# Queries' projection in the split form of three 128-column products, the mask kept once, the ring of normed rows halved

## The edit

From the second tile on the queries are computed in the split form: per block of `W_q` three fp32r products of 128 columns accumulate in one place of the bank (24 products a tile where there were 8 fp32 ones). The first tile keeps the fp32 form. `W_q` is loaded into what later is `o_T`, and VectorE splits it once, behind the last norming of the input. Two new buffers of fp32r hold the parts; room for them comes from the mask, now [128, 128] and broadcast over four blocks, and from the ring of normed rows, now of four tiles.

```diff
-XN = 2 * IT
+XN = IT
...
-        mask = sb("mask", [P, W])
+        mask = sb("mask", [P, P])
...
-        Wq = sb("Wq", [P, H * DK])
...
-        Wk_hi, Wv_hi = [sb(n, [P, H * DK], F32R) for n in ("Wk_hi", "Wv_hi")]
+        Wk_hi, Wv_hi, Wq_hi, Wq_lo = [sb(n, [P, H * DK], F32R) for n in ("Wk_hi", "Wv_hi", "Wq_hi", "Wq_lo")]
...
-        xn_in = [xn[:, IT * g:IT * g + IT, :] for g in range(2)] + \
-                [b_T[:, g * W:(g + 1) * W].rearrange("p (k d) -> p k d", k=IT) for g in range(2)]
+        xn_in = [t[:, g * W:(g + 1) * W].rearrange("p (k d) -> p k d", k=IT) for t in (w_tok, b_T) for g in range(2)]
+
+        Wq = o_T
...
+                def split_projection(job):
+
+                    bank_free(s, job)
+                    for i in range(4):
+                        p = 4 * int(job[-1]) + i
+                        out_part, w = bank[bank_of(job)][:, i * P:(i + 1) * P], slice(p * P, (p + 1) * P)
+                        pe.matmul(out_part, Wq_hi[:, w], xt_hi[:, now], start=True, stop=False, skip_group_check=True)
+                        pe.matmul(out_part, Wq_hi[:, w], xt_lo[:, now], start=False, stop=False, skip_group_check=True)
+                        ins = pe.matmul(out_part, Wq_lo[:, w], xt_hi[:, now], start=False, stop=True,
+                                        skip_group_check=True)
+                    done(job, ins)
...
-                    pe.wait_ge(xT_ready, 1 if s < IT else NI)
                     if first:
+                        pe.wait_ge(xT_ready, 1)
                         pe.wait_ge(wq_in, 16)
-                    projection("q0", Wq)
+                        projection("q0", Wq)
+                    else:
+                        pe.wait_ge(xt_split_ready, s + 1)
+                        if s == 1:
+                            pe.wait_ge(Wq_split_ready, 1)
+                        split_projection("q0")
...
-                    projection("q1", Wq)
+                    if first:
+                        projection("q1", Wq)
+                    else:
+                        split_projection("q1")
...
+                if s == 1:
+                    act.wait_ge(Wq_split_ready, 1)
                 if not first:
                     copy("o0", o_T[:, 0:W])
...
             normalise(NI - 1)
+            dve.wait_ge(wq_in, 16)
+            weight_split(Wq, Wq_hi, Wq_lo[:], Wq_split_ready)
...
-                    dve.tensor_tensor(dst, bank[bank_of(job)][:], mask[:], ALU.mult)\
+                    four = [v.rearrange("p (h t) -> p h t", t=P) for v in (dst, bank[bank_of(job)][:])]
+                    dve.tensor_tensor(four[0], four[1], mask[:].unsqueeze(1).to_broadcast([P, W // P, P]), ALU.mult)\
                        .then_inc(drained[bank_of(job)], 1)
...
-        "mask": np.tile(later, (1, IT)),
+        "mask": later,
```

More of the change, by code:

```diff
@@ L401, in sandwich @@
         kv_step, Wk_split_ready, Wv_split_ready = sem("kv_step"), sem("Wk_split_ready"), sem("Wv_split_ready")
+        Wq_split_ready = sem("Wq_split_ready")
         xt_hi_ready, xt_split_ready = sem("xt_hi_ready"), sem("xt_split_ready")
@@ L522, in _ @@
             sp.dma_start(ident[:], a["ident"]).then_inc(ident_in, 16)
-            sp.dma_start(Wq[:], a["W_q"]).then_inc(wq_in, 16)
+            sp.dma_start(Wq, a["W_q"]).then_inc(wq_in, 16)
             sp.dma_start(Wk, a["W_k"]).then_inc(wk_in, 16)
```

## The computation

```python
def _hla(x, W_q, W_k, W_v, W_o):
    q = (x @ W_q).reshape(b, t, H, DK).transpose(1, 0, 2, 3)
    k = (x @ W_k).reshape(b, t, H, DK).transpose(1, 0, 2, 3)
    v = (x @ W_v).reshape(b, t, H, DV).transpose(1, 0, 2, 3)
    def step(carry, qkv):
        S_K, C_QV, G = carry
        k_C = jnp.einsum('bhk,bhkv->bhv', k_t, C_QV)
        G = G + k_t[..., :, None] * k_C[..., None, :]
        S_K = S_K + k_t[..., :, None] * k_t[..., None, :]
        C_QV = C_QV + q_t[..., :, None] * v_t[..., None, :]
        S_C = jnp.einsum('bhkj,bhjv->bhkv', S_K, C_QV)
        o_t = jnp.einsum('bhk,bhkv->bhv', q_t, S_C - G)
...
x = x + _layernorm(_L0_attn_ref(_layernorm(x, axis=-1), ...), axis=-1)
x = x + _layernorm(_L0_ffn_ref(_layernorm(x, axis=-1), ...), axis=-1)
x = x + _layernorm(_L1_attn_ref(_layernorm(x, axis=-1), ...), axis=-1)
x = x + _layernorm(_L1_ffn_ref(_layernorm(x, axis=-1), ...), axis=-1)
```

## The kernel as it stood

| | |
|---|---|
| time, median of 3 runs | 733.27 us (732.72 to 736.45) |
| the profiled execution | 734.63 us, span 732.8 us, mean granted TensorE clock 0.951 |
| PE (TensorE matmul) busy | 638.3 us, 87% |
| PEld (TensorE weight load) busy | 566.8 us, 77% |
| DVE (VectorE) | 509.6 us, 70% |
| ACT (ScalarE) | 353.5 us, 48% |
| POOL (GpSimd) | 326.8 us, 45% |
| L896, the queries' products, PE | 256 records, 34.3 us busy, 289 ns each, 0.7 us idle before |
| L906, one of the three products of keys and values | 64 records, 25.6 us busy, 401 ns each |

### One profiled run, no edit

How to read it: one execution, slowest core, us unless ns; L and a number is a source line. 1 busy time by engine, 2 the same in 40 slices (tenths; PEclk the granted TensorE clock), 3 DMA queues, 4 the chain that set the end, 5 groups by cost and what they waited for, 6 DMA issues and landing times. The chain is left out here.

```text
span 732.8 us, 18073 instructions
## 1 busy us (share of the span) xinstructions
PE 638.3 (87%) x6992; PEld 566.8 (77%) x6992; DVE 509.6 (70%) x1360; ACT 353.5 (48%) x817; POOL 326.8 (45%) x328
## 2 busy tenths in 40 slices
PE   4998999999999999999999999999995795535994
PEld 3897898899788978897989788978894783424773
DVE  6577476287658765877577667766775779956886
ACT  3532434562646374647454645465454245432441
POOL 3144001260377047614771566157516726632763
PEclk9999899999999999999999999999999797865998
DMA  8400000341045004401350124023501503301000
GB/s 304 141 16 17 2 1 16 89 102 30 15 119 114 18 26 109 121 12 26 108 130 1 47 88 131 2 47 89 131 2 47 215 1 87 144 1 59 0 30 29
DMA packets 35129, 48.86 MB, mean 67 GB/s; under 512 B 3810, under 2 KB 16740, under 8 KB 34660
## 3 DMA queue, kind: packets, MB, share of 16 engines
q1 hardware_dynamic: 35044, 47.71, 23.1%
HBM read 42.20 MB, written 1.31 MB: 59 GB/s over the span
## 5 line engine op out<-in xcount | busy, mean ns | idle before, releaser
L1353 ACT ACTIVATE arena<-bank 128x512 f32<-128x512 f32 x222 | 123.3, 594 | 92.3 <-PE bank L907 43.4
L1468 ACT ACTIVATE arena<-bank 128x256 f32<-128x256 f32 x160 | 61.5, 384 | 127.9 <-PE bank L1138 127.9
L1136 PE MATMUL bank<-arena_r,weights_r 128*128 128x256 f32 x320 | 98.7, 309 | 11.3 <-DVE arena L1855 9.9
L1887 DVE TENSOR_TENSOR arena<-bank,mask 128x512 f32<-128x512 f32 x128 | 79.7, 682 | 24.7 <-PE bank L930 19.9
L1855 DVE TENSOR_TENSOR arena<-bank,arena 128x256 f32<-128x256 f32 x160 | 66.6, 423 | 39.0 <-ACT arena L1468 38.0
L1138 PE MATMUL bank<-arena_r,weights_r 128*128 128x256 f32 x320 | 91.6, 286 | 0.0
L1137 PE MATMUL bank<-arena_r,weights_r 128*128 128x256 f32 x320 | 91.6, 286 | 0.0
L1071 PE MATMUL bank<-w2T,arena 128*128 128x128 f32 x640 | 86.0, 278 | 0.2
L1071 PEld LDWEIGHTS bank<-w2T,arena 128*128 128x128 f32 x640 | 79.1, 193 | 1.2 <-DVE arena L1855 0.9
L1693 DVE TENSOR_TENSOR_SCAN hs<-bank,state,drive 128x256 f32<-128x256 f32 x96 | 66.5, 734 | 10.1 <-ACT bank L1297 7.8
L1136 PEld LDWEIGHTS bank<-arena_r,weights_r 128*128 128x128 f32 x320 | 62.3, 195 | 14.4 <-DVE arena L1855 12.6
(11 more groups left out here) (214 smaller groups left out, 1406.6 us busy)
## 6 DMA issues: line engine op xcount, KB each, us to landing
bc_ring<-bc_rows SPq DMA_DIRECT2D x48, 512.0 KB, 4.9
arena<-bc_rows SPq DMA_DIRECT2D x16, 512.0 KB, 10.0
arena<-arena SPq DMA_DIRECT2D x32, 128.0 KB, 5.1
x<-x_dram SPq DMA_DIRECT2D x4, 256.0 KB, 7.3
weights<-w1T_dram SPq DMA_DIRECT2D x1, 1024.0 KB, 5.6
weights<-w3T_dram SPq DMA_DIRECT2D x1, 1024.0 KB, 7.8
w2T<-w2T_dram SPq DMA_DIRECT2D x1, 1024.0 KB, 10.1
arena<-W_dram SPq DMA_DIRECT2D x4, 256.0 KB, 2.8
```

What stands on the lines that cost most here:

```text
L1136: pe.matmul(ab, w_hi[:, e, part_m], xg_hi, start=True, stop=False)
L1353: act.activation(dst, bank[bank_of(job)][:], ACT.Copy).then_inc(drained[bank_of(job)], 1)
L1468: act.activation(sil[:, m, :], bank[2 * m][:, 0:G], ACT.Silu).then_inc(sil_ready, 1)
L1887: dve.tensor_tensor(dst, bank[bank_of(job)][:], mask[:], ALU.mult)\
```

## A guess before measuring

The prediction took TensorE, 87% busy, to bound the kernel. It summed 14.0 us for products plus 2 for the split minus 2.5 taken up, about +13.5 us, to 746.8 us, 8 times in 10 between 738 and 755.

## Measured

The edit cost 2.2% of the run time.

The changed kernel took 750.36 us (median of 4, 748.25 to 753.22) against 734.01 us of the kernel before on the same chips: a ratio of 1.0219, 95% interval 1.0191 to 1.0247. It is slower by about 16 us; 746.8 us had been forecast, between 738 and 755.

The account below looks back on a forecast made before the run.

Parts of the forecast that it names:

- A short fp32r product costs its load, not its moving columns: Queries' projection on TensorE: each of 24 fp32r products of 128 columns comes at the load's pace, 0.113 us, not about 0.06 us.
- The size of that term: Queries' projection: 24 loads taking 2.71 us replace 16 taking 1.78 us, 0.93 us more a tile, 14.0 us over 15 tiles.
- What is added goes into the time nearly one for one: TensorE's jobs follow almost without a gap inside a slot, so the queries' projection time goes nearly fully into the kernel's.
- The split of W_q on VectorE costs 2 us at the start: Ahead of the first mask products, which the second slot needs: cast and subtraction, about 2 us together, once, on the path.
- Scan-preparing slots take up 2 to 3 us: Slots preparing a scan group: TensorE waits of some tenths of a microsecond behind the queries absorb 2 to 3 us in all.
- Mask and ring cost nothing: Mask product on VectorE: with the broadcast operand it should cost what it did; smaller mask transfer and halved ring gain nothing.
- That they end no wait: The smaller mask transfer and the halved ring were to give nothing that ends a wait.

## Looking back

### Why the prediction was right, and where two of its terms were not

The main cause: the change replaces 16 loads of 128x128 weights a tile by 24, and in this stage TensorE's time is the number of its loads times 0.112 us, with 0.1 to 0.2 us for the handover to the next stage. The stage grew from 1.98 to 2.82 us, 0.84 us in each of 15 tiles, 12.6 us of about 16. With one of the three products left out, 16 loads again, the kernel took 733.86 us, 0.9975 of the kernel before, with the rest of the change in place.

**A short fp32r product costs its load, not its moving columns: right.** The forecast read this from fp32 products of 8 columns whose loads still came every 0.113 us (it took the four records for four products; they are two products of two records each, and the pace of a load is the same), and from loads that last 192 ns in both forms. Two runs showed it for fp32r: with 64 moving columns instead of 128 the products still came 0.11 us apart; with 64 weight columns instead of 128 they came 0.05 to 0.07 us apart, and the kernel took 737.59 us, 12.0 us less than the changed kernel beside it (749.56). The Trainium skill, TensorE: Matmul & The Clock Gate, section LDWEIGHTS (loading the stationary operand), gives a load as its columns divided by 1.2, in ns, which is 107 ns for 128 and 53 ns for 64. The runs agree, with 0.112 us and about 0.06 us.

**The size of that term: 14.0 us forecast, 12.6 us measured.** The forecast multiplied loads only, 0.93 us a tile. What is left of the stage beside its loads was 0.20 us before (1.98 - 16 x 0.111) and is 0.13 us now (2.82 - 24 x 0.112), so that the tile grew by 0.84 us.

**What is added goes into the time nearly one for one: right.** After a tile's queries the later stages stood 0.83 to 0.85 us further back than before. In two early tiles it did not stay. In the second the scores had been waiting 0.65 us for the transfer of the other halves of the queries, and that wait was gone. In the fourth TensorE had waited 4.84 us for VectorE, busy there with centring the experts' weights, and waited 4.02 us now.

**The split of W_q on VectorE costs 2 us at the start: wrong.** That was the step that failed. With the small mask, the halved ring and the split, and the projection in fp32, the kernel took 734.99 us, and without the split 735.55 us; the second slot began at 22.90 and 23.12 us. VectorE did go straight from the split to the first mask products there, but these began only 0.7 us later than in the kernel before, as `W_k` had landed sooner, and TensorE began its second slot while they still ran, with no wait for them in the trace. The second slot of the changed kernel did begin 2.2 us late, which looks like the forecast; that the figure fits is luck, for it is something else: the first tile's twelve wide products ran at 0.43 us apart, the 1.2 GHz level, up to 18 us, where the kernel before had 0.23 us from 14.1 us on. In the Trainium skill, TensorE: Matmul & The Clock Gate, section Part 1: The HAM clock gate, the full clock comes only after sustained activity, at a moment that shifts with the phase of the monitor. The traces agree in that the first tile starts at the 1.2 GHz level in every profile. Both profiles of the changed kernel and those of its three variants had the late rise, though, and none of the three with the fp32 projection, so chance alone is a poor reading; which difference delays it stays open. What it cost in the end no run separates; with two products a tile the rise was late as well, and the kernel took 733.86 us all the same.

**Scan-preparing slots take up 2 to 3 us: wrong place.** Setting the two traces side by side shows about 2 us taken up, all of it before 81 us: 0.72 and 0.83 us in the two early tiles named above, and 0.48 us in a stretch at half clock behind the second of them that was shorter. Of these only the 0.83 us at the wait for VectorE can be put down to the longer queries: with the fp32 projection and the small mask that wait was 4.85 us, as before, while the wait for the transfer was gone and the stretch at half clock shorter there too. In the later slots nothing was given back on balance. The `a` scores waited 0.72 us for one of ScalarE's copies in two slots where they had not before, which put all that follows 1.0 us back each time, and no longer did so in one. That the queries cause this is not shown: one of the two waits stands in both runs with the fp32 projection as well. The first profile of the changed kernel also has, in an expert group, a wait for VectorE of 1.94 us that had been 1.12 us, and behind it a stretch at half clock from 469 to 472 us; the two cost 2.4 us. The second profile of the same kernel has no such stretch there and took as long in all (749.88 us), so it is not shown that this loss belongs to the change.

**Mask and ring cost nothing: right.** Alone they made a ratio of 0.9994 (0.997 to 1.0018), and the mask product took 683 ns after 682 ns. That they end no wait did not hold: the 0.65 us that the second tile's scores waited for a transfer was gone in both runs that had them with the fp32 projection. In the time it does not show.

So the forecast's 13.5 us was 14.0 for the products, 2 for the split and 2.5 taken up. Measured from the two traces it is 12.6 for the products, 2.2 for the late clock rise, 2.0 taken up early, 2.4 for the wait and clock stretch at 467 to 472 us, and about 1 us on balance of the other later shifts, the `a` scores' above all: 16.2 us. The forecast of 746.8 us was 3.6 us short of the 750.36 measured: its largest term was right in kind and nearly in size, and of the two small ones neither arose as it said.

### What to carry to other kernels

Count the weight loads, not the multiply-adds: a product of 128 moving columns or fewer costs the columns of the weights that it loads, here 0.112 us for 128, so the fp32 form with two records beats a split form with three. Keys and values have the split form with a long moving part, 512 columns and 0.23 us for each product; there the load is not what a product costs, but no run here compares them with fp32. Before the price of a new stage on a neighbouring engine goes into the sum, look at when the bounding engine first waits for what comes behind that stage: here 1.85 us of VectorE put its next work back by 0.7 us and TensorE not at all.

### What the runs showed of the hardware that was not expected

A TensorE that is never idle can still lose its clock. With 48 products of 64 moving columns in a row, each behind a full load, TensorE was 100% busy by the profile, and 3.2 to 5.3 us after the first of them, in each of the 15 tiles, the granted clock fell to half; over the execution it was 0.901 instead of 0.952. This kernel, run once, lost 74 us where 24 further products in 15 tiles explain 40; another 17 us are the slow last products of these stages. With 24 products of 128 columns, equally load-bound, no such fall was seen in that place, but their row ends after 2.8 us, so whether the few columns or the length of the row does it is not shown.
